# First cross attention of a two-layer decoder: four transposes set between score products instead of behind them

## Chip, cores and metric

One core of one Trainium2 chip. The metric is device time in microseconds (us) of one execution of the whole program. The change concerns TensorE (PE) in one stage; VectorE (DVE), ScalarE (ACT), GpSimd (POOL) and SyncE (SP) run the rest of that stage.

## What is computed

A decoder of two layers on 16 sequences of 56 tokens, width 128. Each layer has self attention, cross attention to a context of 1500 keys per sequence, and a mixture of experts. The change lies in the first layer's cross attention, which the reference writes as

```python
xn = _layernorm(x, ln_gamma, ln_beta)
q = (xn @ w_q).reshape(B, SQ, NUM_HEADS, DIM_HEAD)        # 16 heads
...
scores = jnp.einsum('bqhd,bkhd->bhqk', q * SCALE, k)
attn = jax.nn.softmax(scores, axis=-1)
out = jnp.einsum('bhqk,bkhd->bqhd', attn, v).reshape(B, SQ, INNER)
out = out @ w_out + b_out
return out * jnp.tanh(gate[0])
```

The kernel folds the key and value weights into the query and the output, so that each of the 16 sequences ("batches") attends with 16 x 56 = 896 query rows straight to its context of 1500 x 128.

## The kernel before

**Tiles.** The 896 query rows of a batch are TILES = 7 tiles of 128 rows. The 1500 keys are CH = 3 chunks of 500 columns; a chunk is CB = 4 blocks of 125 keys. `cross(b, first, last)` on PE works through one batch; batch 0 and batch 15 are written out, batches 1 to 14 are a hardware loop.

**One chunk on PE.** `scores(t, c)` (L1307 to L1312) makes the scores of tile t and chunk c in PSUM bank c, as three accumulating products of 128x500: high part of q by high part of the context (L1310), high by low (L1311), low by high (L1312). The last one signals `s_psum`. `transpose_probs(b, t, c, free)` (L1314 to L1320) turns the finished probabilities of tile t, chunk c: four transposes of 128x125 by the identity (L1318) into bank 3 + c, of which the last signals `pT_psum`. Before the first of them it waits (L1316) until DVE has read that bank for the tile before (`pT_lo_ready`). In the texts S1, S2, S3 are the three products of a chunk, T0 to T3 its four transposes.

**One tile on PE.** PE's order is written out by hand. In iteration t (0 to 5) of `cross`, for each chunk c, it waits for the exponentials of tile t (`p_ready`, L1378), makes the scores of the next tile t + 1 for that chunk, and transposes the probabilities of tile t. After the three chunks follow nine products with the context's rows (`weigh`, L1326 to L1328): for t = 0, 1, 2 those of the batch before (512 columns each; batch 0 has none there), for t = 3, 4, 5 those of this batch (384 columns), with four small transposes of the row sums (L1340) ahead of them at t = 3. After t = 5 a second set of nine follows, and then the transposes of the last tile, with no scores beside them.

```python
for c in range(CH):
    pe.wait_ge(p_ready, CH * (TILES * b + t) + c + 1)
    scores(t + 1, c)
    transpose_probs(b, t, c, not (first and t == 0))
```

**The other engines, in their order for tile t.** DVE takes the maximum of each score chunk of tile t + 1 (`maximum`, L945, released by S3), then the negated row maximum (L947), the sum and reciprocal of tile t (L952, L954), and then the low parts of the three transposed chunks of tile t (`transposed_lo`, L961), each of which signals `pT_lo_ready`. ACT makes the exponentials of a tile chunk by chunk (`probabilities`, L683, an ACTIVATE and the read of its sum, which signals `p_ready`), and then copies the three transposed chunks to SBUF as their high parts (`transposed_hi`, L690, released by T3). At the end of a batch DVE (L934) and POOL (L511 to L533) split the next batch's context and queries into high and low parts; POOL begins when all scores of the batch are done.

Of the kernel before, what the change touches and what calls it, by code (L numbers as in the profile page):

```python
# [14 lines left out]
def build(nc, a, out):  # L15
# [9 lines left out]
    P = 128  # L25
# [10 lines left out]
    TILES = QROWS // P  # L36
    HALF_TILES = PAIRS // 2
    KB = 12
    KW = KEYS // KB
    CH = 3  # L40
    CB = KB // CH
# [27 lines left out]
    with outer:  # L69
        def sem(name):  # L70
            return outer.enter_context(nc.semaphore(name))

        def sb(name, shape, dt=F32, scope=outer):
            return scope.enter_context(nc.sbuf_tensor(name, shape, dt))

        psum = outer.enter_context(nc.psum_tensor("psum", [P, 8, 512], F32))
        bank = [psum[:, n, :] for n in range(8)]
# [9 lines left out]
        ident = sb("ident_sb", [P, P])  # L87
# [76 lines left out]
        prow = [flat[:, s * KEYS:(s + 1) * KEYS] for s in range(2)]  # L164
# [134 lines left out]
        pT_psum, pT_hi_ready, pT_lo_ready = sem("pT_psum"), sem("pT_hi_ready"), sem("pT_lo_ready")  # L299
# [36 lines left out]
        def tile(t, n):  # L336

            return t[:, 2 * n:2 * n + 2, :].rearrange("p a b -> p (a b)")

        def half_bank(n):  # L340
            return bank[n][:, 0:HCOLS].rearrange("p (a b) -> p a b", a=HALF)
# [833 lines left out]
        def _(pe):  # L1175
            T = nc.tensor
# [11 lines left out]
            def attention(L, taken, values_early, values_out, values_first, values_all, w, vbias):  # L1188
# [49 lines left out]
                values_early()  # L1238
                pe.wait_ge((q0_ready, q1_ready)[L], 2)
                scores(0)  # L1240
                if L:
                    scores(1)
                values_out()
                if not L:
                    scores(1)
                for sem_ready, count in values_first:
                    pe.wait_ge(sem_ready, count)
                for i in range(PAIRS):
                    if 1 <= i < PAIRS - 1:
                        scores(i + 1)  # L1250
                    transpose_probs(i)
                    if i == 0:
                        for sem_ready, count in values_all:
                            pe.wait_ge(sem_ready, count)
                        T.matmul(bank[1][:, 0:D], vbias.to_broadcast([P, P]), w, start=True, stop=True).then_inc(bias_psum[L], 1)
                    else:
                        if i == 2:
                            pe.wait_ge(bias_ready[L], 1)
                        weigh(i - 1)
# [44 lines left out]

            fold(wq0T, wk0T, G_BANKS, g_psum)

            def scores(t, c):  # L1307
                q, k = slice(t * P, (t + 1) * P), slice(c * CW, (c + 1) * CW)
                o = bank[c][:, 0:CW]
                T.matmul(o, q_hi[:, q], cT_hi[:, k], start=True, stop=False)  # L1310
                T.matmul(o, q_hi[:, q], cT_lo[:, k], start=False, stop=False)  # L1311
                T.matmul(o, q_lo[:, q], cT_hi[:, k], start=False, stop=True).then_inc(s_psum, 1)  # L1312

            def transpose_probs(b, t, c, free):  # L1314
                if free:
                    pe.wait_ge(pT_lo_ready, CH * (TILES * b + t) + c + 1 - CH)  # L1316
                for j in range(CB):
                    ins = T.transpose(bank[3 + c][0:KW, j * P:(j + 1) * P],  # L1318
                                      prow[t % 2][:, (CB * c + j) * KW:(CB * c + j + 1) * KW], ident[:])
                ins.then_inc(pT_psum, 1)  # L1320

            def weigh(g, part):
# [8 lines left out]
            def spread_sums(g, b1):  # L1331

                pe.wait_ge((oA_raw, oB_raw)[g], b1)
                if g == 0:
                    pe.wait_ge(row_recip, TILES * (b1 - 1) + TA)
                else:
                    pe.wait_ge(late_sums, b1)
                for t in range((TA, TB)[g]):
                    r = rlate[:, t:t + 1] if g else rsum[:, t:t + 1]
                    ins = T.transpose(bank[6 + g][:, t * P:(t + 1) * P], r.to_broadcast([P, P]), ident[:])  # L1340
                ins.then_inc((rA_psum, rB_psum)[g], 1)

            def weigh_first(b, first, part):

                if part == 0:
                    pe.wait_ge(pT_lo_ready, CH * (TILES * b + TA))
                    if not first:
                        pe.wait_ge(oA_norm, b)
                if part in (0, PARTS // 2):
                    pe.wait_ge(cn_lo_ready, 2 * b + 1 + part // (PARTS // 2))  # L1350
                ins = weigh(0, part)
                if part == PARTS - 1:
                    ins.then_inc(oA_psum, 1)

            def weigh_rest(b1, part):

                if part == 0:
                    pe.wait_ge(pT_lo_ready, CH * TILES * b1)
                ins = weigh(1, part)
                if part == PARTS // 2 - 1:  # L1360
                    ins.then_inc(oB_half, 1)
                if part == PARTS - 1:
                    ins.then_inc(oB_psum, 1)

            def cross(b, first, last):
                for c in range(CH):
                    pe.wait_ge(low_ready, LOWS * b + c + 1)
                    if c == 0:
                        pe.wait_ge(cT_lo_ready, b + 1)
                    scores(0, c)  # L1370
                if not first:
                    weigh_rest(b, 0)
                    spread_sums(0, b)
                for t in range(TILES - 1):
                    if t == 0:
                        pe.wait_ge(low_ready, LOWS * b + LOWS)
                    for c in range(CH):
                        pe.wait_ge(p_ready, CH * (TILES * b + t) + c + 1)  # L1378
                        scores(t + 1, c)
                        transpose_probs(b, t, c, not (first and t == 0))  # L1380
                    if t < TA:
                        if not first:
                            weigh_rest(b, t + 1)
                    else:
                        if t == TA and not first:
                            spread_sums(1, b)
                        weigh_first(b, first, t - TA)
                weigh_first(b, first, PARTS - 1)
                for c in range(CH):
                    pe.wait_ge(p_ready, CH * (TILES * b + TILES - 1) + c + 1)  # L1390
                    transpose_probs(b, TILES - 1, c, True)
# [9 lines left out]
            pe.wait_ge(q_act, HEADS)  # L1401
            pe.wait_ge(q_dve, HEADS)
            cross(0, True, False)
            with pe.Fori(1, BATCH - 1) as b:
                cross(b, False, False)
            cross(BATCH - 1, False, True)
            for part in range(PARTS):
                weigh_rest(BATCH, part)
# [5 lines left out]
            for h in range(HEADS):  # L1414
                for g in range(2):
                    ins = T.matmul(half_bank(g), WVO[:, h, :], qs0[:, HALF * g:HALF * (g + 1), h, :], start=(h == 0), stop=(h == HEADS - 1))  # L1416
# [3 lines left out]
            for t in range(PAIRS):  # L1420
                ins = T.transpose(bank[2 + t // 4][:, (t % 4) * P:(t % 4 + 1) * P], tile(YT, t), ident[:])
# [126 lines left out]
            for n in range(PAIRS):  # L1548
                ins = T.matmul(bank[4 + n // 4][:, (n % 4) * P:(n % 4 + 1) * P], tile(vpT, n), woxT[:], start=True, stop=True)
# [9 lines left out]
            for t in range(PAIRS):  # L1559
                ins = T.matmul(bank[4][:, t * E1:(t + 1) * E1], tile(RT, t), routerT[:], start=True, stop=True)  # L1560
# [8 lines left out]
            for g in range(FGS):  # L1569
                for n in range(E1 * HC):  # L1570
# [3 lines left out]
                    for t in range(FG):  # L1574
                        ins = T.transpose(bank[n % 4][:, t * P:(t + 1) * P], hn[:, FG * g + t, n, :], ident[:])
                    ins.then_inc(hT_psum, 1)
                pe.wait_ge(hT_ready, E1 * HC * (g + 1))
                for t in range(FG):
                    if g:
                        pe.wait_ge(f_scaled, FG * (g - 1) + t + 1)  # L1580
                    for e in range(E1):
                        for c in range(HC):
                            ins = T.matmul(bank[4 + t][:, e * D:(e + 1) * D], hT[g][:, HC * e + c, t, :], fw2[:, HC * e + c, :],
                                           start=(c == 0), stop=(c == HC - 1))
# [76 lines left out]
```

## Time and profile before

| what | value |
|---|---|
| median of 3 runs | 1105.17 us (1103.36 to 1105.89) |
| the profiled execution | 1107.58 us, of which its span is 1105.8 us |
| granted TensorE clock, mean over the span | 0.961 of full speed |
| PE busy | 1004.9 us, 91% of the span |
| DVE busy | 713.2 us, 64% |
| ACT busy | 591.8 us, 54% |
| POOL busy | 315.7 us, 29% |

The stage of the change runs from about 98 us to about 740 us of the span. A start is counted from the span's start. A matmul's row gives how long the product is in the engine, of which much overlaps its neighbours; how often PE takes a new one is read from the starts, or from the chain of work that ended last, whose pieces do not overlap.

### The profile page before, as it was taken

The page shows a single profiled execution, that of the slowest core. Times are in us where ns is not written, and L with a number is a line of the kernel's source. Part 1 is how long each engine was busy: PE and PEld are TensorE (multiplying, and loading weights), DVE is VectorE, ACT ScalarE, POOL GpSimd, SP SyncE. Part 2 cuts the span into 40 slices and gives each one's busy share as a digit, 9 for nine tenths or more (in the row PEclk, how much of TensorE's full clock was granted, in tenths as well). Part 3 has the DMA queues.
Part 4 walks back from the last instruction along what each step waited for, and adds up shares of the span by engine and source line. Part 5 has one row for each costly group of instructions (what it writes and reads, how often), then busy time and mean ns, then how long its engine had stood idle before and what let it go on. Part 6 is the DMA issues. An engine that isn't in the chain of part 4 may idle for free.

```text
span 1105.8 us, 18855 instructions
## 1 busy us (share of the span) xinstructions
PE 1004.9 (91%) x6528; PEld 814.0 (74%) x6528; DVE 713.2 (64%) x1640; ACT 591.8 (54%) x1324; POOL 315.7 (29%) x277
## 2 busy tenths in 40 slices
PE   5778899999999999999999999988999967699774
PEld 3454788988888898898888889874677744467454
DVE  4843878878877887887887788741211166543596
ACT  3433766766676676676667667630433313255341
POOL 7203033323314323332331433300312146200120
PEclk9989999999999999999999999999899988799797
DMA  4000001011110100101111010000455700374000
GB/s 137 2 29 28 29 30 55 28 46 38 36 47 28 56 28 30 53 28 48 35 40 43 28 56 28 1 1 1 133 150 159 229 4 2 112 216 121 1 1 17
DMA packets 25579, 59.44 MB, mean 54 GB/s; under 512 B 2980, under 2 KB 16292, under 8 KB 25540
## 3 DMA queue, kind: packets, MB, share of 16 engines
q1 hardware_dynamic: 25540, 58.91, 17.2%
q8 instruction: 26, 0.43, 0.2%
q14 instruction: 13, 0.11, 0.0%
HBM read 58.44 MB, written 0.46 MB: 53 GB/s over the span
## 4 chain that ended last, share of the span: by engine, by line
PE 78%; DVE 12%; issue 4%; ACT 3%; POOL 1%; DMA 1%; DVEq 0%; POOLq 0%; SPq 0%; ACTq 0%
PE psum L1318 12%; PE psum L1310 6%; PE psum L1326 6%; PE psum L1328 6%; PE psum L1327 6%; PE psum L1312 6%; PE psum L1311 6%; PE psum L1455 5%; PE psum L1443 5%; DVE work L945 2%; PE psum L1400 2%; PE psum L1416 2%; PE psum L1495 2%; PE psum L1515 2%; DVE pTB_lo L961 2%
## 5 line engine op out<-in xcount | busy, mean ns | idle before, releaser
L945 DVE TENSOR_REDUCE work<-psum 128x1 f32<-128x500 f32 x336 | 224.7, 676 | 104.0 <-PE psum L1312 104.0
L683 ACT ACTIVATE work<-psum,work 128x500 f32<-128x500 f32 x336 | 223.0, 678 | 46.2 <-DVE work L947 46.2
L1318 PEld LDWEIGHTS psum<-ident_sb,work 128*125 128x125 f32 x1344 | 194.1, 188 | 22.6
L1318 PE MATMUL psum<-ident_sb,work 128*125 128x128 f32 x1344 | 196.7, 273 | 0.0
L1310 PE MATMUL psum<-cT_hi,q_hi 128*128 128x500 f32 x336 | 152.6, 454 | 10.9 <-ACT work L683 8.7
L690 ACT ACTIVATE pTB_hi<-psum 125x512 fp32r<-125x512 f32 x192 | 111.3, 598 | 79.3 <-PE psum L1318 76.8
L1312 PE MATMUL psum<-cT_hi,q_lo 128*128 128x500 f32 x336 | 131.0, 390 | 0.0
L1311 PE MATMUL psum<-cT_lo,q_hi 128*128 128x500 f32 x336 | 130.7, 389 | 0.0
L690 ACT ACTIVATE pTA_hi<-psum 125x512 fp32r<-125x512 f32 x144 | 86.1, 598 | 72.8 <-PE psum L1318 72.2
L961 DVE TENSOR_TENSOR pTB_lo<-psum,pTB_hi 125x512 fp32r<-125x512 f32 x192 | 119.8, 679 | 5.1 <-ACT pTB_hi L690 5.1
L501 POOL CAST cn_hi<-craw 125x768 fp32r<-125x768 f32 x32 | 26.4, 824 | 221.7 <-PE psum L1328 120.2
L961 DVE TENSOR_TENSOR pTA_lo<-psum,pTA_hi 125x512 fp32r<-125x512 f32 x144 | 89.6, 678 | 0.0
L1310 PEld LDWEIGHTS psum<-cT_hi,q_hi 128*128 128x128 f32 x336 | 63.7, 190 | 24.8 <-ACT work L683 10.5
L1326 PE MATMUL psum<-pTB_hi,cn_hi 125*128 125x512 f32 x192 | 79.3, 413 | 1.7 <-DVE pTB_lo L961 1.7
L460 POOL TENSOR_TENSOR rstd<-vare,neghalf 128x4 f32<-128x4 f32 x18 | 18.4, 1029 | 202.1 <-DVE vare L800 202.0
L1328 PE MATMUL psum<-pTB_hi,cn_lo 125*128 125x512 f32 x192 | 75.5, 393 | 0.0
L1327 PE MATMUL psum<-pTB_lo,cn_hi 125*128 125x512 f32 x192 | 75.1, 391 | 0.0
L1312 PEld LDWEIGHTS psum<-cT_hi,q_lo 128*128 128x128 f32 x336 | 63.4, 189 | 12.8
L683 ACT ACTIVATION_READ_ACCUMULATOR work<-psum,work 128x1 f32 x336 | 69.6, 207 | 0.0
L1326 PE MATMUL psum<-pTA_hi,cn_hi 125*128 125x384 f32 x192 | 68.9, 359 | 0.0
L511 POOL CAST q_hi<-qs 128x128 fp32r (+1 forms) x30 | 16.8, 558 | 173.8 <-PE psum L1312 173.8
L1311 PEld LDWEIGHTS psum<-cT_lo,q_hi 128*128 128x128 f32 x336 | 64.4, 192 | 2.5
(238 smaller groups left out, 1769.1 us busy)
## 6 DMA issues: line engine op xcount, KB each, us to landing
craw<-ctx_in SPq DMA_DIRECT2D x16, 750.0 KB
ctraw<-ctxT_in SPq DMA_DIRECT2D x16, 750.0 KB, 4.2
ect<-ctxT_in SPq DMA_DIRECT2D x16, 750.0 KB, 6.7
ecr<-ctx_in SPq DMA_DIRECT2D x16, 672.0 KB
w1s<-w_in SPq DMA_DIRECT2D x8, 256.0 KB, 3.3
w2s<-w_in SPq DMA_DIRECT2D x8, 256.0 KB, 2.9
ecr<-ctx_in SPq DMA_DIRECT2D x16, 78.0 KB
fw_sb<-fw_in SPq DMA_DIRECT2D x2, 512.0 KB, 5.0
```

The costliest lines, as they stand in the source:

```text
L683: A.activation(prow[t % 2][:, c * CW:(c + 1) * CW], bank[c][:, 0:CW], ACT.Exp, bias=nmax[:, t % 2:t % 2 + 1], accum_out=csum[:, t, c:c + 1 ...
L690: A.activation(pT_hi[g][:, CB * c:CB * (c + 1), w:w + P], bank[3 + c][0:KW, :].rearrange("p (j q) -> p j q", j=CB), ACT.Copy).then_inc(pT_ ...
L945: V.reduce_max(cmax[:, t % 2, c:c + 1], bank[c][:, 0:CW], AX.X).then_inc(chunk_max, 1)
L961: V.tensor_tensor(pT_lo[g][:, j, w:w + P], bank[3 + c][0:KW, :].rearrange("p (j q) -> p j q", j=CB), pT_hi[g][:, j, w:w + P].bitcast(F32), ...
L1310: T.matmul(o, q_hi[:, q], cT_hi[:, k], start=True, stop=False)
L1311: T.matmul(o, q_hi[:, q], cT_lo[:, k], start=False, stop=False)
L1312: T.matmul(o, q_lo[:, q], cT_hi[:, k], start=False, stop=True).then_inc(s_psum, 1)
L1318: ins = T.transpose(bank[3 + c][0:KW, j * P:(j + 1) * P], prow[t % 2][:, (CB * c + j) * KW:(CB * c + j + 1) * KW], ident[:])
L1326: T.matmul(o, cn_hi[:, j, :], pT_hi[g][:, j, :], start=(j == 0), stop=False)
L1327: T.matmul(o, cn_hi[:, j, :], pT_lo[g][:, j, :], start=False, stop=False)
L1328: ins = T.matmul(o, cn_lo[:, j, :], pT_hi[g][:, j, :], start=False, stop=(j == KB - 1))
L1443: T.matmul(half_bank(n % 4), w1s[s][:, f * P:(f + 1) * P], halves(HT, h), start=True, stop=True).then_inc(up_psum, 1)
```

## The change

The three products of a chunk and its four transposes come in another order on PE: S1, T0, S2, T1, S3, T2, T3 in place of S1, S2, S3, T0, T1, T2, T3. The wait for `pT_lo_ready` stands ahead of S1, where it stood ahead of T0. The number of instructions, their operands and their signals stay. The transposes of the last tile of a batch keep their form.

```diff
-            def scores(t, c):
+            def scores(t, c, between=lambda j: None):
                 q, k = slice(t * P, (t + 1) * P), slice(c * CW, (c + 1) * CW)
                 o = bank[c][:, 0:CW]
                 T.matmul(o, q_hi[:, q], cT_hi[:, k], start=True, stop=False)
+                between(0)
                 T.matmul(o, q_hi[:, q], cT_lo[:, k], start=False, stop=False)
+                between(1)
                 T.matmul(o, q_lo[:, q], cT_hi[:, k], start=False, stop=True).then_inc(s_psum, 1)
 
+            def transpose_one(t, c, j):
+                return T.transpose(bank[3 + c][0:KW, j * P:(j + 1) * P], prow[t % 2][:, (CB * c + j) * KW:(CB * c + j + 1) * KW], ident[:])
+
+            def transposes_free(b, t, c):
+                pe.wait_ge(pT_lo_ready, CH * (TILES * b + t) + c + 1 - CH)
+
+            def scores_and_transposes(b, t, c, free):
+
+                if free:
+                    transposes_free(b, t, c)
+                scores(t + 1, c, lambda j: transpose_one(t, c, j))
+                transpose_one(t, c, 2)
+                transpose_one(t, c, 3).then_inc(pT_psum, 1)
+
...
@@ cross
                     for c in range(CH):
                         pe.wait_ge(p_ready, CH * (TILES * b + t) + c + 1)
-                        scores(t + 1, c)
-                        transpose_probs(b, t, c, not (first and t == 0))
+                        scores_and_transposes(b, t, c, not (first and t == 0))
```

## Rows read from the trace of the kernel before

**Rows 1.** The page, busy time, share of the span and instructions: PE.

```profile
PE 1004.9 (91%) x6528; PEld 814.0 (74%) x6528; DVE 713.2 (64%) x1640; ACT 591.8 (54%) x1324; POOL 315.7 (29%) x277
```

**Rows 2.** One batch: length, busy us of PE, PEld, DVE, ACT, POOL; granted clock; DMA.

```profile
302.74:342.19 39.45, 39.27 (x226) 34.76 (x226) 31.68 (x68) 27.14 (x66) 13.30 (x13) 1.00 0.10 39
```

**Rows 3.** The chain that ended last, inside that batch: start us, us, what.

```profile
306.38 0.23 PE psum L1326
...
308.45 0.23 PE psum L1310
308.68 0.23 PE psum L1311
308.91 0.22 PE psum L1312
309.13 0.44 PE psum L1318 x4
309.57 0.23 PE psum L1310
...
322.23 0.44 PE psum L1318 x4
322.66 0.43 PE psum L1340 x4
323.10 0.18 PE psum L1326
...
324.68 0.23 PE psum L1310
```

**Rows 4.** Weight loads by line and shape; a timeline; a line's durations (min/median/max ns).

```profile
L1318 PEld LDWEIGHTS psum<-ident_sb,work 128*125 128x125 f32 x1344 | 194.1, 188 | 22.6
L1340 PEld LDWEIGHTS psum<-ident_sb,work 128*128 128x128 f32 x112 | 13.5, 136 | 2.7 <-ACT qs L678 0.6
...
916.91 0.82 PE L1209 MATMUL psum<-ident_sb,WVO 128*112 128x128 f32 x6
...
L1209 PE MATMUL psum<-ident_sb,WVO x64: 272/273/462, 913.0 to 947.3; 128*112 128x128 f32 x64
```

**Rows 5.** Timeline ahead of iteration t = 5: DVE, ACT and weight loads.

```profile
327.63 0.68 DVE L945 TENSOR_REDUCE work<-psum 128x1 f32<-128x500 f32 x1 [0.44 <-PE psum L1312]
328.68 0.67 DVE L961 TENSOR_TENSOR pTB_lo<-psum,pTB_hi 125x512 fp32r<-125x512 f32 x1
...
329.12 0.20 ACT L683 ACTIVATION_READ_ACCUMULATOR work<-psum,work 128x1 f32 x1
...
329.12 0.19 PEld L1328 LDWEIGHTS psum<-pTA_hi,cn_lo 125*128 125x128 f32 x1
329.38 0.19 PEld L1310 LDWEIGHTS psum<-cT_hi,q_hi 128*128 128x128 f32 x1
```

**Rows 6.** The same ahead of iterations t = 1 and t = 4.

```profile
307.03 0.67 DVE L961 TENSOR_TENSOR pTA_lo<-psum,pTA_hi 125x512 fp32r<-125x512 f32 x1
...
308.07 0.19 PEld L1310 LDWEIGHTS psum<-cT_hi,q_hi 128*128 128x128 f32 x1
...
323.31 0.67 DVE L961 TENSOR_TENSOR pTB_lo<-psum,pTB_hi 125x512 fp32r<-125x512 f32 x1
...
324.18 0.19 PEld L1328 LDWEIGHTS psum<-pTA_hi,cn_lo 125*128 125x128 f32 x1
324.35 0.19 PEld L1310 LDWEIGHTS psum<-cT_hi,q_hi 128*128 128x128 f32 x1
```

**Rows 7.** Timeline at the change of batch: DVE, weight loads, PE.

```profile
337.25 0.69 DVE L961 TENSOR_TENSOR pTB_lo<-psum,pTB_hi 125x512 fp32r<-125x512 f32 x1 [0.26 <-ACT pTB_hi L690]
338.66 0.19 PEld L1310 LDWEIGHTS psum<-cT_hi,q_hi 128*128 128x128 f32 x1 [0.27 <-POOL cT_lo L533]
342.19 0.50 PE L1310 MATMUL psum<-cT_hi,q_hi 128*128 128x500 f32 x1 [0.18 <-ACT work L683]
```

**Rows 8.** The chain that ended last, in batch 0 between t = 1 and t = 2.

```profile
116.02 0.60 ACT pTA_hi L690
116.61 0.67 ACT work L683 x2
...
117.33 0.49 PE psum L1310
```

More of the change, by code:

```diff
@@ L1310, in scores @@
                 T.matmul(o, q_hi[:, q], cT_hi[:, k], start=True, stop=False)
+                between(0)
                 T.matmul(o, q_hi[:, q], cT_lo[:, k], start=False, stop=False)
+                between(1)
                 T.matmul(o, q_lo[:, q], cT_hi[:, k], start=False, stop=True).then_inc(s_psum, 1)
+            def transpose_one(t, c, j):
[8 more added lines that the diff above has]
+                transpose_one(t, c, 3).then_inc(pT_psum, 1)
             def transpose_probs(b, t, c, free):
                 if free:
-                    pe.wait_ge(pT_lo_ready, CH * (TILES * b + t) + c + 1 - CH)
+                    transposes_free(b, t, c)
                 for j in range(CB):
-                    ins = T.transpose(bank[3 + c][0:KW, j * P:(j + 1) * P],
-                                      prow[t % 2][:, (CB * c + j) * KW:(CB * c + j + 1) * KW], ident[:])
+                    ins = transpose_one(t, c, j)
                 ins.then_inc(pT_psum, 1)
```

## The prediction
> **What bounds the kernel now.** I read the page first, then one batch by stretch, then the chain that ended last, then the timelines around the places where PE waits. On the page PE is the busiest engine by far [rows 1]. In one batch of the stage, 39.45 us long, PE is busy 39.27 us at a granted clock of 1.00 (the 2.4 GHz level), DVE 31.68 and ACT 27.14 [rows 2]. So within a batch the order of PE's own work sets the time, and a wait of PE that is added comes out at the end.
>
> The chain shows what each instruction costs PE. S1, S2 and S3 take 0.23, 0.23 and 0.22 us, the four transposes 0.44 together, 0.11 each; a chunk is 1.12 us, from 308.45 to 309.57 [rows 3]. The nine products behind the chunks take 2.07 us with 512 columns (306.38 to 308.45) and 1.58 with 384 (323.10 to 324.68) [rows 3].
>
> The junction to look at is the one from the last S3 of a tile to the first S1 of the next iteration. S3 releases DVE's maximum, then come the row maximum, the exponentials on ACT, and S1 may start; on DVE the reciprocal and the low parts follow. Ahead of t = 5 the last maximum starts at 327.63, having waited 0.44 us for S3; the exponential's sum is read by 329.12 + 0.20 = 329.32; the weight load of S1 starts at 329.38, 0.06 later [rows 5]. That load comes 0.26 us after the load before it (329.12), where at t = 4 it is 0.17 (324.18, 324.35) [rows 5, 6]: here PE already waits. The load may be 0.07 late without cost (a 384-column product takes 0.18, and a product follows its load by 0.11, as in the runs of transposes), so this junction has no slack left. DVE's first low part, which signals pT_lo_ready, ends at 328.68 + 0.67 = 329.35, 0.03 after the exponential [rows 5]; today that matters to nobody, since T0 asks for it three products later.
>
> Ahead of t = 1 the same low part ends at 307.03 + 0.67 = 307.70 and the load of S1 starts at 308.07, 0.37 later; at t = 4 it is 324.35 - 323.98, again 0.37 [rows 6]. Those junctions have slack.
>
> **The change, part by part.**
> *Instructions.* Nothing is added or removed, no DMA moves and no other engine's queue changes. 288 chunks are reordered (16 batches, 6 iterations, 3 chunks).
>
> *PE's rate in the new order.* If a transpose took 0.11 only because the next weight load stands bare behind it, putting it between long products could hide that. The rows speak against it. Weight loads of 188 ns (L1318) and of 136 ns (L1340) run behind the same spacing: four transposes in 0.44 and four in 0.43 [rows 3, 4]. And with 112 columns to load instead of 125, six transposes of L1209 span 0.82 us; one alone is in the engine for 0.27, so five more add 0.55, 0.11 each [rows 4]. The transposes thus cost their own stream of 128 plain fp32 columns, which goes along into any order. A change from transpose to product is already in each chunk (T3 to S1), and the sum of a chunk, 0.68 + 0.44 = 1.12, leaves no room for a price of it. I take 0 for the rate. The rows round to 0.01 us, so the bounds are 0.01 per chunk either way: 288 x 0.01 = 2.9 us less or more.
>
> *Later scores.* S3 now ends behind T0 and T1, 2 x 0.11 = 0.22 us later in its chunk; T3 ends when it did, so ACT's copies (L690) keep their place. The three maxima of each tile, the row maximum, the exponentials and the low parts behind them all move by 0.22. Cover for it: the junctions at t = 1 to 4 have 0.37 or more, and 0.15 is left. At t = 5 there is none: 0.22 us is paid in each batch.
>
> *The wait moved ahead of S1.* S1 now also asks for the low part, which ends 0.03 after the exponential. At t = 5 that is 0.03 more; elsewhere it falls inside the slack. Queued behind it on PE are the chunk's seven instructions, and DVE and ACT wait for those. Together the load of S1 goes from 329.38 to 329.35 + 0.22 + 0.06 = 329.63: 0.25 us. Bounds: 0.20, if ACT, not DVE, sets part of the present time; 0.31, if a second wait in a row costs a release of 0.06 once more.
>
> *Change of batch.* DVE's first low part of the last tile waits 0.26 us for ACT's copy [rows 7]. DVE arrives 0.22 later, so this cover just holds, with 0.04 left; if it fails, what is late next is the chain of maxima to the S1 at 342.19, where PE now waits 0.18 [rows 7]. POOL begins a batch's split when all scores are done and is 0.22 later against PE too. PE waits for it already, 0.27 at the weight load of 338.66 [rows 7]; PE then has the 0.18 of idle time and the load ahead of 342.19 to lose, so I count nothing.
>
> *Batch 0* has no products of a batch before, so PE waits for the exponentials at t = 1, 2 and 3 as well; the second of these stands in [rows 8]. It also lacks the transposes of the row sums ahead of t = 4, whose 0.43 us [rows 3] are more than the 0.37 of slack there. Five junctions of 0.25, then. The lower end is 0.1 for some of these, because ACT's copy stands directly ahead of the exponential in the chain [rows 8] and copies do not move.
>
> *Sum.* 15 x 0.25 + 5 x 0.25 = 5.0 us slower. Lower bound 15 x 0.20 + 5 x 0.1 - 2.9 = 0.6, upper 20 x 0.31 + 2.9 = 9.1. The profiled execution took 1107.58 us, 2.4 above the median of the runs, and would come to 1112.6. Against the median of 1105.17: 1110.2, within 1105.8 to 1114.3.
>
> **The rivals.**
> *Faster: hidden loads.* It decides on what paces a transpose. If it is the weight load, and loads could run two ahead, a transpose would cost only its columns. By the rows of 512 and 384 columns (2.07 / 9 = 0.230, 1.58 / 9 = 0.176) a column costs 0.42 ns, so 128 columns would be 0.176 - 256 x 0.00042 = 0.07 us, and T0, T1, T2 would each give back 0.04: 288 x 3 x 0.04 = 35 us, less the 5.0 of the junctions: 1075.6. For it: PE is saturated, so all of it would count. Against it: the equal spacing behind loads of 136 and 188 ns, and that even a load-paced T0 would leave the load of S2 bare behind it. The Trainium skill (TensorE: Matmul & The Clock Gate, section LDWEIGHTS) puts a load at its columns divided by 1.2 per ns, an estimate of 104 ns for 125 columns, and its section Back-to-back issue gap puts a warm 128-column product at about 56 ns. By that rule a run of transposes is paced by loads, and the hidden part would be an estimate of 3 x 48 ns per chunk, 41 us in all. The trace does not bear it out: a load of 112 columns changes nothing in the spacing. Chance 0.06.
>
> *No change.* The 0.22 is absorbed, because the engines settle into another phase: S1 late at t = 5 shifts its own maxima, and the 0.18 us that PE idles at the change of batch takes part of it back. 15 x 0.25 less 15 x 0.18 leaves 1.1 us, and batch 0 at its lower 0.5 makes it 1.6: 1106.8. For it: the idle time is there. Against it: that wait hangs on the chain from the last tile's transposes, which move along. Chance 0.14.
>
> *Slower by the switch.* Alternating fp32 transposes and products costs something per switch that the once-per-chunk pattern does not show. Four more switches in each of 288 chunks at 0.01: 11.5 us, with the junctions 1121.7. Against it the 1.12 per chunk. Chance 0.06.
>
> **How the numbers follow.** My forecast (0.74) is 1110.2, its own range 1105.8 to 1114.3. The range given, 1105.5 to 1114.3, takes in this and the no-change rival and leaves out the other two, 0.12, and what lies beyond the ends. A measurement of this kernel can tell about 0.2% (2.2 us) from no change. Slower by more than that: most of the forecast (0.71) and the switch (0.06), 0.77. Within it: the no-change rival (0.14) and the forecast's lower end (0.02), 0.16. Faster: the first rival and a rate at its lower bound, 0.07.
>
> **What would show it.** Right: chunks still 1.12 us in the chain; the maximum's start in each chunk 0.22 later against PE's first product; at t = 5 of every batch the load of S1 about 0.3 us late and released by DVE's L961, not by ACT's L683; t = 1 to 4 without a wait; a batch about 0.25 longer than 39.45. Wrong: chunks shorter than 1.10 or longer than 1.14, waits at other junctions, or a longer idle time than 0.18 at the change of batch.

## The result and the profile after

| | before | after |
|---|---|---|
| median of the runs | 1104.26 us (4 runs) | 1113.97 us (4 runs) |
| ratio after to before | | 1.0084, 95% interval 1.0067 to 1.0101 |
| span of the profiled execution | 1105.8 us | 1111.5 us |
| one batch, mean of fourteen | 39.43 us | 39.97 us |

The change costs 9.3 us (0.0084 x 1104.26). The two profiled spans differ by 5.7 only: the one of before was an execution above the median, and its batch 0 held a stretch at a lower clock (last section). Batches in the middle of the stage are therefore compared. A batch is counted from its first S1 of t = 0 to that of the next; fourteen of them, from the second batch's S1 to the sixteenth's, run from 145.04 to 697.07 us before and from 144.69 to 704.33 after. They are regular: each lies within 0.07 us of its kernel's mean.

PE's rate first. The chain that ended last, two chunks of the changed kernel (start us, us, what; L1310, L1312 and L1314 are now S1, S2 and S3, L1317 the transposes). In all rows the bracket at the end gives how long the engine was idle ahead of the instruction, and what ended that:

```profile
310.29 0.23 PE psum L1310
310.52 0.11 PE psum L1317
310.63 0.23 PE psum L1312
310.86 0.11 PE psum L1317
310.97 0.22 PE psum L1314
311.19 0.22 PE psum L1317 x2
311.41 0.23 PE psum L1310
...
312.53 0.23 PE psum L1310
```

A chunk takes 1.12 us, as in [rows 3]. Each product costs what it did and each transpose 0.11, between products as in a row. So no weight load was hidden behind a longer product, and no switch between products and transposes costs anything that can be seen.

Next the junction ahead of t = 5, which answers to [rows 5]: timelines of DVE, ACT and the weight loads.

```profile
329.67 0.68 DVE L945 TENSOR_REDUCE work<-psum 128x1 f32<-128x500 f32 x1 [0.44 <-PE psum L1314]
...
330.71 0.67 DVE L961 TENSOR_TENSOR pTB_lo<-psum,pTB_hi 125x512 fp32r<-125x512 f32 x1
...
331.15 0.19 ACT L683 ACTIVATION_READ_ACCUMULATOR work<-psum,work 128x1 f32 x1
...
330.93 0.19 PEld L1343 LDWEIGHTS psum<-pTA_hi,cn_lo 125*128 125x128 f32 x1
331.46 0.19 PEld L1310 LDWEIGHTS psum<-cT_hi,q_hi 128*128 128x128 f32 x1 [0.34 <-DVE pTB_lo L961]
```

The load of S1 comes 0.53 us behind the load before it, where it was 0.26, and its releaser is now DVE's low part (L961). It starts 0.12 after the exponential's sum is read (331.15 + 0.19 = 331.34) and 0.08 after the low part ends (331.38); before it was 0.06 after the sum. So the load of S1 is 0.27 us late here.

Last the change of batch, which answers to [rows 7], with the DVE instruction that was not among the rows of before. DVE and POOL of the changed kernel, then its PE (the weight load that waits for POOL, and S1 of t = 0):

```profile
341.15 0.57 DVE L988 COPY work<-work 128x4 f32<-128x4 f32 x1
341.63 0.67 DVE L945 TENSOR_REDUCE work<-psum 128x1 f32<-128x500 f32 x1
...
340.87 0.82 POOL L511 CAST q_hi<-qs 128x768 fp32r x1
...
340.98 0.19 PEld L1310 LDWEIGHTS psum<-cT_hi,q_hi 128*128 128x128 f32 x1 [0.49 <-POOL cT_lo L533]
...
344.59 0.49 PE L1310 MATMUL psum<-cT_hi,q_hi 128*128 128x500 f32 x1 [0.29 <-ACT work L683]
```

The same stretch of the kernel before, and its last copy, after the last batch:

```profile
339.06 0.34 DVE L988 COPY work<-work 128x4 f32<-128x4 f32 x1
339.31 0.67 DVE L945 TENSOR_REDUCE work<-psum 128x1 f32<-128x500 f32 x1
...
338.55 0.83 POOL L511 CAST q_hi<-qs 128x768 fp32r x1
...
733.31 0.16 DVE L988 COPY work<-work 128x4 f32<-128x4 f32 x1
```

DVE copies four numbers per partition (L988) ahead of the next batch's maxima. The copy took 0.34 us and takes 0.57, and in both kernels it ends 0.02 to 0.03 after POOL's cast (339.40 against 339.38; 341.72 against 341.69). Only the last of these copies has no cast beside it, and it takes 0.16 in both kernels. The cast belongs to POOL's split of the next batch, which begins when all scores are done; the scores are done 0.22 us later against the rest, and so the cast and the copy end later, then the maxima, the exponentials, and S1.

PE is late by itself as well: its weight load at 340.98 waits 0.49 us for POOL, where it waited 0.27 [rows 7]. Both ways to S1 are thus longer by 0.22, which is why a late copy leaves the idle time ahead of S1 as it was. That it grew from 0.18 to 0.29 belongs to the moved wait, as e1 and e2 below show.

### The profile page after: what moved, and what is told of

The parts are those of the page before. It is cut to its first block, busy times and chain, and to the rows that moved or that the text cites. A ratio compares the mean times of both kernels' runs of the same rounds, so it can differ in the third digit from the quotient of the medians.

```text
span 1111.5 us, 18971 instructions
## 1 busy us (share of the span) xinstructions
PE 1007.1 (91%) x6528; PEld 811.5 (73%) x6528; DVE 718.5 (65%) x1640; ACT 601.6 (54%) x1324; POOL 316.0 (28%) x277
## 4 chain that ended last, share of the span: by engine, by line
PE 77%; DVE 14%; issue 4%; ACT 3%; POOL 1%; DMA 0%; DVEq 0%; POOLq 0%; SPq 0%; ACTq 0%
PE psum L1317 12%; PE psum L1310 7%; PE psum L1341 6%; PE psum L1343 6%; PE psum L1342 6%; PE psum L1312 6%; PE psum L1314 6%; PE psum L1469 5%; PE psum L1457 5%; DVE work L945 2%; PE psum L1414 2%; PE psum L1430 2%; PE psum L1509 2%; PE psum L1529 2%; DVE pTB_lo L961 2%
## 5 line engine op out<-in xcount | busy, mean ns | idle before, releaser
L1317 PE MATMUL psum<-ident_sb,work 128*125 128x128 f32 x1344 | 289.5, 272 | 0.0
L1317 PEld LDWEIGHTS psum<-ident_sb,work 128*125 128x125 f32 x1344 | 239.9, 188 | 12.9
L1310 PE MATMUL psum<-cT_hi,q_hi 128*128 128x500 f32 x336 | 153.3, 456 | 15.2 <-ACT work L683 5.7
L1312 PE MATMUL psum<-cT_lo,q_hi 128*128 128x500 f32 x336 | 154.7, 460 | 0.0
L1314 PE MATMUL psum<-cT_hi,q_lo 128*128 128x500 f32 x336 | 154.3, 459 | 0.0
L961 DVE TENSOR_TENSOR pTB_lo<-psum,pTB_hi 125x512 fp32r<-125x512 f32 x192 | 119.8, 680 | 1.7 <-ACT pTB_hi L690 1.1
L961 DVE TENSOR_TENSOR pTA_lo<-psum,pTA_hi 125x512 fp32r<-125x512 f32 x144 | 89.6, 678 | 0.0
L1310 PEld LDWEIGHTS psum<-cT_hi,q_hi 128*128 128x128 f32 x336 | 63.3, 188 | 34.9 <-issue 12.5
L1314 PEld LDWEIGHTS psum<-cT_hi,q_lo 128*128 128x128 f32 x336 | 63.3, 188 | 13.3
L1312 PEld LDWEIGHTS psum<-cT_lo,q_hi 128*128 128x128 f32 x336 | 63.4, 189 | 12.2
L683 ACT ACTIVATION_READ_ACCUMULATOR work<-psum,work 128x1 f32 x336 | 67.0, 199 | 0.0
```

Source lines behind the costliest of these rows:

```text
L683: A.activation(prow[t % 2][:, c * CW:(c + 1) * CW], bank[c][:, 0:CW], ACT.Exp, bias=nmax[:, t % 2:t % 2 + 1], accum_out=csum[:, t, c:c + 1 ...
L961: V.tensor_tensor(pT_lo[g][:, j, w:w + P], bank[3 + c][0:KW, :].rearrange("p (j q) -> p j q", j=CB), pT_hi[g][:, j, w:w + P].bitcast(F32), ...
L1317: return T.transpose(bank[3 + c][0:KW, j * P:(j + 1) * P], prow[t % 2][:, (CB * c + j) * KW:(CB * c + j + 1) * KW], ident[:])
```

## The experiments

Each run was compared with runs of the kernel before on the same chip. The batch is the mean of the fourteen.

| run | what it is | ratio to before, 95% interval | batch, us |
|---|---|---|---|
| before | old order | 1 | 39.43 |
| after | new order, wait ahead of S1 | 1.0084 (1.0067 to 1.0101) | 39.97 |
| e1_wait_at_t0 | new order, wait ahead of T0 | 1.0055 (1.0034 to 1.0076) | 39.81 |
| e2_wait_only | old order, wait ahead of S1 | 1.0039 (1.0021 to 1.0056) | 39.59 |
| e3_first_two_chunks | new order in chunks 0 and 1 | 1.0013 (0.9999 to 1.0028) | 39.55 |
| e4_last_chunk | new order in chunk 2 | 1.0067 (1.0047 to 1.0087) | 39.91 |
| e5_after_reduce | after, copy made a reduction | 1.0035 (1.0023 to 1.0047) | 39.58 |
| e6_before_reduce | before, copy made a reduction | 0.9969 (0.9955 to 0.9982) | 39.21 |
| e7_order_reduce | e1, copy made a reduction | 1.0008 (0.9995 to 1.0021) | 39.41 |

**The new order without the moved wait (e1).**

```diff
-                if free:
-                    transposes_free(b, t, c)
-                scores(t + 1, c, lambda j: transpose_one(t, c, j))
+                def between(j):
+                    if free and j == 0:
+                        transposes_free(b, t, c)
+                    transpose_one(t, c, j)
+                scores(t + 1, c, between)
```

> The new order alone: the wait for pT_lo_ready goes back to stand ahead of T0, now between S1 and T0. Theory (three parts: later S3, a second wait ahead of S1, a copy on DVE that is held at the change of batch): only the second part goes. In the changed kernel the load of S1 comes 0.12 us after the exponential's sum where it is the last to be waited for, before 0.05; 0.07 at t = 5 and at t = 0 of 15 batches and at five junctions of batch 0 makes 35 x 0.07 = 2.5 us less than the changed kernel, so about 1111.4, ratio to before about 1.0065. Rival (the place of the wait costs nothing, everything is the later S3): as the changed kernel, ratio 1.0085.

Measured 1.0055; the rival's 1.0085 lies outside the interval, though this interval and that of the changed kernel overlap. The batches part them: 39.81 against 39.97, 0.16 shorter. The weight load of S1 at t = 5, and S1 at the change of batch:

```profile
330.77 0.19 PEld L1310 LDWEIGHTS psum<-cT_hi,q_hi 128*128 128x128 f32 x1 [0.27 <-ACT work L683]
...
343.81 0.50 PE L1310 MATMUL psum<-cT_hi,q_hi 128*128 128x500 f32 x1 [0.18 <-ACT work L683]
```

S1 is released by ACT again, and PE's weight loads are idle 0.07 less than in the changed kernel (0.27 against 0.34). At the change of batch the copy is as late as in the changed kernel (0.56), but PE idles 0.18 again.

**The moved wait without the new order (e2).**

```diff
+                        if not (first and t == 0):
+                            pe.wait_ge(pT_lo_ready, CH * (TILES * b + t) + c + 1 - CH)
                         scores(t + 1, c)
-                        transpose_probs(b, t, c, not (first and t == 0))
+                        transpose_probs(b, t, c, False)
```

> The moved wait alone: the old order S1 S2 S3 T0 to T3, with the wait for pT_lo_ready ahead of S1. Theory: 0.07 to 0.1 at each of some 35 junctions where S1 is waited for, 2.5 to 3.5 us, ratio 1.0023 to 1.003. Rival (the wait is free): ratio 1.000.

Measured 1.0039, with the forecast of 1.0023 to 1.003 inside the interval and 1.000 outside it. A batch is 0.16 longer. At t = 5 the low part ends at most 0.04 us behind the exponential's sum in the rows shown. At the change of batch it has long been set: DVE's low parts end some three microseconds ahead of S1. There the kernel before and e2 show

```profile
341.95 0.19 ACT L683 ACTIVATION_READ_ACCUMULATOR work<-psum,work 128x1 f32 x1
342.19 0.19 PEld L1310 LDWEIGHTS psum<-cT_hi,q_hi 128*128 128x128 f32 x1 [0.42 <-ACT work L683]
```

```profile
342.23 0.19 ACT L683 ACTIVATION_READ_ACCUMULATOR work<-psum,work 128x1 f32 x1
342.55 0.19 PEld L1310 LDWEIGHTS psum<-cT_hi,q_hi 128*128 128x128 f32 x1 [0.49 <-issue]
342.55 0.49 PE L1310 MATMUL psum<-cT_hi,q_hi 128*128 128x500 f32 x1 [0.26 <-ACT work L683]
```

The load comes 0.05 us after the exponential's sum without the second wait (342.14, 342.19) and 0.13 with it (342.42, 342.55). So a wait that is already satisfied costs 0.08 where it stands directly ahead of an S1 that PE is waiting for. At t = 5, where the low part is late as well, the two shares were not separated.

**The new order in part of the chunks (e3, e4).**

```diff
+                        if c < CH - 1:          # e3; c == CH - 1 in e4
                             scores_and_transposes(b, t, c, not (first and t == 0))
+                        else:
+                            scores(t + 1, c)
+                            transpose_probs(b, t, c, not (first and t == 0))
```

Both stand on e1, with the wait ahead of T0.

> The new order for chunks 0 and 1 of each tile, the old order for chunk 2, the wait ahead of T0 in all. Theory: only the S3 of the last chunk is followed by a junction without slack, and PE's rate is the same in both orders: ratio 1.000 within 0.001, chunk still 1.12 us. Rival (each switch between transposes and products costs something): two thirds of what the changed kernel loses, ratio about 1.0055. Rival (weight loads are hidden): faster, ratio below 0.99.

> The new order for chunk 2 of each tile alone, the wait ahead of T0 in all. Theory: as the new order in all chunks with this wait (ratio about 1.0065), since the delay of the last S3 by two transposes, 0.22 us, is the same. Rival (a price per switch): one third of the changed kernel's loss, ratio about 1.003.

e4, with a third of the reordered chunks, loses what e1 loses in all of them (1.0067 against 1.0055, intervals overlapping); e3, with two thirds, 1.0013, just beyond the 0.001 that was stated, with an interval that reaches 1. A price per switch or per chunk would have it the other way round. What counts in the main is the last S3 of a tile, since it alone is followed by a junction without slack. Two remainders stay open. A batch of e3 still loses 0.12 us, in small steps at several junctions, and one of e4 loses 0.10 more than one of e1. Both kernels mix the two orders, and what that costs was not tried.

**DVE's copy (e5, e6, e7).**

```diff
-                V.tensor_copy(rlate, rsum[:, TA:TILES]).then_inc(late_sums, 1)
+                V.reduce_max(rlate, rsum[:, TA:TILES].unsqueeze(2), AX.X).then_inc(late_sums, 1)
```

> The changed kernel, with DVE's copy of the four row sums (L988, 128x4) made by a maximum over one element instead of a copy. Theory: the copy does not take 0.57 us of its own, it is held until POOL's cast (L511) ends, which comes 0.22 us later against DVE than before; the reduction is not held, takes about 0.1, and the maxima and the first S1 of t = 0 come up to 0.42 us earlier in each of 15 batches, until PE's own work ahead of that S1 is the bound: 6 us less than the changed kernel, about 1107.7, ratio to before about 1.003. Rival (the copy waits for the reciprocals, or DVE is slow there for another reason): no change against the changed kernel, ratio 1.0085.

> The kernel before, with the same replacement of the copy. Theory: there the copy takes 0.34 and is held until POOL's cast ends as well; the reduction gives back about 0.22 us in each of 15 batches, 3.3 us: about 1101, ratio 0.997. Rival: ratio 1.000.

> The new order alone (wait ahead of T0) with the reduction in place of DVE's copy: of the three parts only the later S3 stays. Theory, from the batches of the runs so far: against the kernel before a batch gains 0.23 at its change (as the old order with the reduction), loses about 0.2 there again if the late maxima count and nothing if they do not, and loses 0.21 at t = 5; batch 0 loses 1.0 to 1.7. So 39.42 - 0.23 + 0.21 = 39.40 a batch, or up to 39.55, ratio 1.000 to 1.002. Rival (the later S3 costs nothing once the copy is free): as the old order with the reduction, 39.20 a batch, ratio 0.997.

All three came out as the theory had them: 1.0035, 0.9969, 1.0008. DVE and POOL at the change of batch in e5:

```profile
339.23 0.15 DVE L988 TENSOR_REDUCE work<-work 128x4 f32<-128x4 f32 x1
339.29 0.67 DVE L945 TENSOR_REDUCE work<-psum 128x1 f32<-128x500 f32 x1
...
338.94 0.83 POOL L511 CAST q_hi<-qs 128x768 fp32r x1
```

The reduction does the same work in 0.15 us in the middle of POOL's cast (338.94 to 339.77), and the maximum behind it starts at 339.29, half a microsecond before the cast ends. So the copy had waited for the cast and was not slow by itself, as the 0.16 of the last copy, beside no cast, shows too. The Trainium skill (SBUF — State Buffer, section Who interferes with whom) says that a copy on VectorE can enter a mode that takes the port pair it shares with GpSimd, that the later of the two is then held for the other's whole instruction, and that a tensor_reduce on trn2 never is. The trace agrees: held to within 0.03 us of the cast's end in both kernels, not held as a reduction.

**The three parts put together.** The first S1 of t = 0 in two successive batches, from the timelines of e6 and of e7:

```profile
299.30 0.49 PE L1310 MATMUL psum<-cT_hi,q_hi 128*128 128x500 f32 x1
...
338.50 0.49 PE L1310 MATMUL psum<-cT_hi,q_hi 128*128 128x500 f32 x1
```

```profile
302.32 0.49 PE L1310 MATMUL psum<-cT_hi,q_hi 128*128 128x500 f32 x1
...
341.72 0.49 PE L1310 MATMUL psum<-cT_hi,q_hi 128*128 128x500 f32 x1
```

From e6 to e7 the order alone adds 0.20 us a batch, at t = 5 (from the S1 of t = 4, 321.04 and 324.01, to the next batch's first score product, 333.72 and 336.93, it adds 0.24; t = 0 to 3 are 0.05 shorter). The copy adds 0.22 to the old order (39.43 less 39.21) and 0.40 to the new one (e1, 39.81, less 39.41): 0.18 more. The moved wait adds 0.16 (39.97 less 39.81). Together 0.54, the whole difference of a batch; being differences of the same five kernels they must add up to it. What bears them out is other pairs: the moved wait adds 0.16 to the old order as well (e2), and 0.17 where the copy is a reduction (39.58 less 39.41).

The change of batch can be read by itself, from the first product of the next batch's scores to S1 of t = 0. This takes 4.97 us before (337.22 to 342.19) and 4.78 in e6 (333.72 to 338.50), 5.20 in e1 (338.61 to 343.81) and 4.79 in e7 (336.93 to 341.72). So the copy costs 0.19 there in the old order and 0.41 in the new, 0.22 more, which is what S3 is later. With the copy freed the new order costs 0.01.

The fourteen batches make 7.6 us, the last one's t = 5 0.27. In batch 0 one iteration, from t = 2 to t = 3, goes from 4.96 us (117.33 to 122.29) to 5.29 (115.72 to 121.01), 0.33 more; five of them make 1.65. The change from batch 0 to the next goes from 5.00 (140.04 to 145.04) to 5.29 (139.40 to 144.69), 0.29. The sum is 9.8, where 9.3 were measured (7.4 to 11.2 by the interval).

e6 is faster than both kernels: the old order, with the copy made a reduction, 0.9969.

## Why the prediction came out as it did

- *PE's rate is the same in both orders*: right. 1.12 us a chunk before and after; the rivals of hidden loads and of a price per switch are out.
- *S3 is 0.22 us later and t = 5 has no slack*: right in place and size. e7 against e6 shows 0.20; the junctions at t = 1 to 4 of the middle batches absorb it.
- *The wait ahead of S1*: right in kind, mis-sized, and missed at one place. I counted 0.03 for the late low part at t = 5, kept 0.06 for a second wait as a bound, and counted nothing elsewhere because the low part is in time there. The wait costs 0.08 at t = 0, where it is satisfied long before, and as much again at t = 5: 0.16 a batch.
- *Change of batch*: this step failed. I found DVE's 0.26 us of cover and POOL's lateness of 0.22, followed POOL's lateness to PE's weight load only, and wrote "I count nothing". As far as PE's load goes that was right (4.79 in e7 against 4.78 in e6). But POOL's cast also holds DVE's copy, which stands directly ahead of the maxima in DVE's queue. The late cast costs 0.18 us a batch. The copy's rows stood in the trace of before, with 0.34 us where a cast runs and 0.16 where none does; I had not read them.
- *Batch 0*: 0.33 an iteration in place of 0.25, and 0.29 for the change to the next batch, which the sum left out.
- *The sum*: 5.0 was forecast and 9.3 measured. The time, 1113.97 us, lies inside the range, near its upper end, but that is luck in part. The range was set on a median of 1105.17, which a fourth run brought to 1104.26. The difference is beyond the 9.1 that the sum allowed at most, and 2.9 of that allowance were for a change of PE's rate, which did not come; the junctions alone allowed 6.2. Too little are the copy (14 x 0.18 = 2.5), the wait beyond the 0.03 that was counted (14 x 0.13 = 1.8) and batch 0 with its change (0.7): 5.0 by these rows, where 4.3 are missing, within the interval of the measurement.
- *The signs*: those for being right came at the chunk (1.12 us) and at t = 5 (the load 0.27 late, released by L961), but a batch is 0.54 longer and not 0.25. One of the signs for being wrong came too: the idle time at the change of batch grew from 0.18 to 0.29, by the moved wait. The no-change rival hoped that this idle time would take some of the loss back; it did not shrink.

## What to carry to other kernels

Spreading short products between long ones gains nothing where PE takes each at its own pace anyway; what changes is when each result is signalled, so follow every consumer of the signal that moves, on all engines, to the next junction without slack. A short instruction with a long row (here 0.57 us for 128x4 elements) can be a wait in disguise: read which other engine's instruction ends with it, and whether the same instruction has a shorter row elsewhere (0.16). An added wait ahead of an instruction that the engine is already waiting for is not free even where its semaphore is set (here 0.08 us).

## What the runs showed of the hardware that I had not expected

A copy of 128x4 fp32 elements on DVE lasted 0.34 and 0.57 us, to the end of a cast on POOL, and 0.16 with no cast beside it; a reduction with the same result took 0.15 beside the cast. And in batch 0 of the kernel before, two chunks ran at a mean granted clock of 0.56 (part of the stretch at the lower level, 1.2 GHz), 3.85 us instead of 2.24; in e6, with PE's instructions in the same order, the same two chunks had 1.00 (the 2.4 GHz level). Busy time by stretch of before, then of e6 (us, PE, PEld, DVE, ACT, POOL, clock, DMA):

```profile
107.20:111.05 3.85, 3.83 (x15) 3.14 (x13) 1.54 (x3) 1.19 (x2) 2.83 (x3) 0.56 0.31 127
```

```profile
106.30:108.54 2.24, 2.24 (x16) 1.98 (x14) 1.37 (x3) 1.20 (x2) 2.16 (x3) 1.00 0.61 238
```

That is 1.6 us between two executions of the same order, which a comparison of two profiled spans would have put down to the change. In both, PE had idled 1.85 us ahead of the S1 of t = 0 (105.84 and 105.12). Of the nine profiled executions four show the lower clock there (before, e2, e3, e4: 6.54 to 6.72 us from the S1 of t = 0 to that of t = 1) and five do not (4.92 to 5.29), among them all four with the new order in every chunk. Whether the order has a part in it or chance, nine executions do not tell, and so up to 1.6 us of the comparison with before stay uncertain. What decides whether the clock falls there was not tried.
